# Relative attention: early position strips, units of a strip in three PSUM banks, and narrower scratch writes

## The edit

A strip is handled as two units, one for each of its matmuls (128 to 512 columns each, 640 together), in a ring of three PSUM banks: each unit has its own wait, its own matmul, its own copy and its own semaphore count. The content scores have two banks in place of three, with the softmax pipeline's depths `ahead` and `late` smaller. The DMA that writes a step's strips becomes four, one for each 32 partitions, and each writes only the 544 columns of a strip that the skewed read takes from those rows. Eight of the strips (two steps) are made before the value projection, the next four after the second group's projections, the last four of the 16 after the third's. The keys' stack is split ahead of the content queries' (`qv, k, qu` in place of `qv, qu, k`), with the waits to match. The reciprocal of the softmax sums is taken of 64 columns and then copied to 512, in place of one reciprocal that writes 512.

```diff
...
         self.idle = sb("idle", [P, S], F32R)
-        banks = [ctx.enter_context(nc.psum_tensor(f"bank{i}", [P, 512], F32)) for i in range(4)]
-        self.wide = [ctx.enter_context(nc.psum_tensor(f"wide{i}", [P, 1024], F32)) for i in range(2)]
-        self.bank = banks + [wide[:, at:at + 512] for wide in self.wide for at in (0, 512)]
+        self.bank = [ctx.enter_context(nc.psum_tensor(f"bank{i}", [P, 512], F32)) for i in range(8)]
         self.loaded = self.sem("consts_loaded")
...
         eng.wait_ge(*self.copied(max(range(0, self.count, len(self.turns)))))
-        eng.wait_ge(s.inverse, 1)
+        eng.wait_ge(s.inverse, 2)
         for q in range(self.tiles):
...
                 rows = self.sc[:, 0, 0:self.tiles * P].rearrange("p (n d) -> p n d", d=P // H)
-                eng.reciprocal(rows, self.sums.unsqueeze(2).to_broadcast([P, self.tiles * H, P // H])
-                               ).then_inc(s.inverse, 1)
+                eng.reciprocal(self.sums, self.sums).then_inc(s.inverse, 1)
+                eng.wait_ge(s.inverse, 1)
+                eng.tensor_copy(rows, self.sums.unsqueeze(2).to_broadcast([P, self.tiles * H, P // H])
+                                ).then_inc(s.inverse, 1)
             self.copy(eng, i - self.late)
...
     LINE = S + P
+    BLOCK = 32
     HIGHS = 4
-    P_BANKS, Q_BANKS, K_BANKS, V_BANK = (0, 1, 3, 5), (0, 1), (2, 2), 3
+    RING = (5, 6, 7)
+    P_BANKS, Q_BANKS, K_BANKS, V_BANK = (0, 1, 3, 5), (0, 1), (2,), 3
...
             v=lambda n, k: values[:, k, n, :], rows=lambda n: slice(n // 4 * 32, n // 4 * 32 + 32), share=4,
-            banks=(0, 1, 2), turns=(3, 4), av=(5,), acts=lambda q, lane: False, lag=0,
-            weights=[m.mat("ao")], bias="l0_bo", ot=ot, project=0, ahead=2, behind=0, late=4, sums=m.gates[0][:, 0:TB * H],
+            banks=(0, 1), turns=(3, 4), av=(2,), acts=lambda q, lane: False, lag=0,
+            weights=[m.mat("ao")], bias="l0_bo", ot=ot, project=0, ahead=1, behind=0, late=2, sums=m.gates[0][:, 0:TB * H],
             arrived=lambda step: self.landed(step), single=True)
...
     def wrote_at(self, w):
-        return self.wrote[w % self.STAGED], 16 * (w // self.STAGED + 1)
+        return self.wrote[w % self.STAGED], 16 * (P // self.BLOCK) * (w // self.STAGED + 1)
     def write(self, eng, w):
...
         last = (w + 1) * Stack.LANES
-        eng.wait_ge(self.s.pos_act, self.on_act(last))
-        eng.wait_ge(self.s.pos_dve, self.on_dve(last))
-        src = self.pb[:, w % self.STAGED].rearrange("p l n -> p (l n)")
-        eng.dma_start(self.scratch[w].rearrange("(p n) -> p n", p=P), src).then_inc(self.wrote[w % self.STAGED], 16)
+        eng.wait_ge(self.s.pos_act, 2 * self.on_act(last))
+        eng.wait_ge(self.s.pos_dve, 2 * self.on_dve(last))
+        rows = self.scratch[w].rearrange("(p l n) -> p l n", p=P, l=Stack.LANES)
+        for b in range(P // self.BLOCK):
+            mine, at = slice(b * self.BLOCK, (b + 1) * self.BLOCK), P - (b + 1) * self.BLOCK
+            eng.dma_start(rows[mine, :, at:at + S + self.BLOCK],
+                          self.pb[mine, w % self.STAGED, :, at:at + S + self.BLOCK]).then_inc(self.wrote[w % self.STAGED], 16)
     def order(self):
...
         return ([(self.p, g) for g in range(Stack.GROUPS)]
-                + [(stack, g) for g in range(Stack.GROUPS) for stack in (self.qv, self.qu, self.k)])
+                + [(stack, g) for g in range(Stack.GROUPS) for stack in (self.qv, self.k, self.qu)])
...
-        after(eng, self.s.split, j - self.HIGHS + 1)
+        after(eng, self.s.split, j - 1 if stack is self.qu else j - self.HIGHS + 1)
         stack.high(eng, g, self.bank_of(j), self.highs[:, j % self.HIGHS, :]).then_inc(self.s.high, 1)
...
     def split(self, eng, j):
...
-        eng.wait_ge(self.s.high, j + 2 if stack is self.qv else j + 1)
+        eng.wait_ge(self.s.high, j + 1)
         stack.split(eng, g, self.bank_of(j), self.highs[:, j % self.HIGHS, :]).then_inc(self.s.split, 1)
...
     def of_group(self, g):
...
     def early_of(self, g):
-        return range(g * Stack.LANES, (g + 1) * Stack.LANES)
+        return (range(0, 8), range(8, 12), range(12, 16), range(0))[g]
     def on_act(self, t):
...
-    def pos_copied(self, t):
-        return (self.s.pos_dve, self.on_dve(t + 1)) if self.first(t) and t % 2 else (self.s.pos_act, self.on_act(t + 1))
...
-    def window(self, t):
-        return self.m.wide[t % 2 if self.first(t) else 1]
+    def pos_copied(self, u):
+        t, half = divmod(u, 2)
+        if self.first(t) and t % 2:
+            return self.s.pos_dve, 2 * self.on_dve(t) + half + 1
+        return self.s.pos_act, 2 * self.on_act(t) + half + 1
...
+    def unit(self, t, half):
...
+        low = P * (t // Stack.LANES % TB + 1)
+        at, end = ((0, low), (low, self.LINE))[half]
+        return self.m.bank[self.RING[(2 * t + half) % 3]][:, 0:end - at], slice(at, end)
...
             eng.wait_ge(*self.wrote_at(w - self.STAGED))
-        eng.wait_ge(s.pos_ready, t + 1)
-        at = S - P * (w % TB + 1)
-        dst, src = self.pb[:, w % self.STAGED, lane, :], self.window(t)[:, at:at + self.LINE]
-        if dve:
-            eng.tensor_copy(dst, src).then_inc(s.pos_dve, 1)
-        else:
-            eng.activation(dst, src, ACT.Copy).then_inc(s.pos_act, 1)
+        for half in range(2):
+            eng.wait_ge(s.pos_ready, 2 * t + half + 1)
+            src, at = self.unit(t, half)
+            dst = self.pb[:, w % self.STAGED, lane, at]
+            if dve:
+                eng.tensor_copy(dst, src).then_inc(s.pos_dve, 1)
+            else:
+                eng.activation(dst, src, ACT.Copy).then_inc(s.pos_act, 1)
...
     def positions(self, eng, t):
...
             return
-        if self.first(t):
-            if t >= 2:
-                eng.wait_ge(*self.pos_copied(t - 2))
-        else:
-            eng.wait_ge(*self.pos_copied(t - 1))
         group, q = divmod(w, TB)
-        n, i, low, out = Stack.head(group, lane), q * P, P * (q + 1), self.window(t)
+        n, i, low = Stack.head(group, lane), q * P, P * (q + 1)
         queries, keys = self.padded(n, self.qv_pad), self.padded(n, self.p_pad)
-        eng.matmul(out[:, S - low:S], queries[:, i:i + P], keys[:, 1 + S - low:1 + S], start=True, stop=True)
-        up = self.LINE - low
-        eng.matmul(out[:, S:S + up], queries[:, i + 1:i + 1 + P], keys[:, 0:up], start=True, stop=True
-                   ).then_inc(self.s.pos_ready, 1)
+        for half, (first, key) in enumerate(((i, 1 + S - low), (i + 1, 0))):
+            u = 2 * t + half
+            if u >= 3:
+                eng.wait_ge(*self.pos_copied(u - 3))
+            out, at = self.unit(t, half)
+            eng.matmul(out, queries[:, first:first + P], keys[:, key:key + at.stop - at.start], start=True, stop=True
+                       ).then_inc(self.s.pos_ready, 1)
...
-            after(eng, s.split, (1, 2, self.of_group(0)[1] + 1, self.of_group(1)[1] + 1)[g])
+            after(eng, s.split, (1, 2, self.of_group(0)[2] + 1, self.of_group(1)[2] + 1)[g])
             project("q0", g, m.xt[:, :], self.Q_BANKS, s.q_ready)
-            after(eng, s.split, (3, self.of_group(0)[2] + 1, self.of_group(1)[2] + 1, self.of_group(2)[2] + 1)[g])
+            after(eng, s.split, (0, self.of_group(0)[1] + 1, self.of_group(1)[1] + 1, self.of_group(2)[1] + 1)[g])
             project("k0", g, m.xt[:, :], self.K_BANKS, s.k_ready)
...
                 eng.wait_ge(s.zero, 1)
-                eng.wait_ge(s.split, self.of_group(0)[0] + 1)
             for t in self.early_of(g):
+                if t % (Stack.LANES * TB) == 0:
+                    eng.wait_ge(s.split, self.of_group(0)[0] + 1)
                 self.positions(eng, t)
...
         eng.wait_ge(s.v_out, 1)
-        eng.wait_ge(*self.pos_copied(self.EARLY * Stack.LANES - 2))
         self.core.pe(eng, lambda i: self.positions(eng, i + self.EARLY * Stack.LANES))
```

## What the kernel has to compute

```python
def _relative_shift(pos_score):
    B, Hh, S1, S2 = pos_score.shape
    padded = jnp.concatenate([jnp.zeros((B, Hh, S1, 1)), pos_score], axis=-1)
    padded = padded.reshape(B, Hh, S2 + 1, S1)
    return padded[:, :, 1:].reshape(B, Hh, S1, S2)

content = (q + u_bias) @ k.T            # per head
pos     = _relative_shift((q + v_bias) @ p.T)
attn    = softmax((content + pos) * scale) @ v
```

## The kernel as it stood

| | before |
|---|---|
| median of 3 runs, us | 936.68 (932.51 to 946.85) |
| profiled execution, us | 936.38 |
| its span on the slowest core (core 6), us | 934.5 |
| spans of the 8 cores, us | 918.7 to 934.5 |
| busy on core 6: PE / DVE / ACT, us | 819.3 / 559.4 / 433.2 |
| scratch writes | 16 x 1280 KB, 9.4 us to landing |
| scratch reads | 16 x 1024 KB, 9.6 us to landing |

### Profiler output for the unedited kernel

The page is one execution under the profiler, slowest core; times in us unless marked ns, Lnnn a source line. Parts: engine busy times, 40 slices in busy tenths (PEclk is TensorE's granted clock), DMA queues, the critical chain, the costliest instruction groups (busy, mean ns, idle before and its releaser), DMA issues. The chain is left out here.

```text
span 934.5 us, 13770 instructions; the slowest of 8 cores (918.7 to 934.5 us)
## 1 busy us (share of the span) xinstructions
PE 819.3 (88%) x4613; PEld 582.3 (62%) x4613; DVE 559.4 (60%) x1415; ACT 433.2 (46%) x966; POOL 242.7 (26%) x290
## 2 busy tenths in 40 slices
PE   4789999876997999978988999879799988987978
PEld 2345655565883356656875775369567757854758
DVE  4457666643444776644437885464568857755944
ACT  2457676313660056627638661410376604215932
POOL 1000000002322634452319760032297500000000
PEclk9657777676998999997999999779799998985989
DMA  4199998204103300022022210000322002100001
GB/s 137 56 297 297 310 312 293 57 1 139 46 1 113 103 1 2 2 72 89 24 76 102 77 43 23 18 1 2 115 72 86 26 22 82 52 4 0 2 25 34
DMA packets 32103, 75.04 MB, mean 80 GB/s; under 512 B 5009, under 2 KB 16289, under 8 KB 29730
## 3 DMA queue, kind: packets, MB, share of 16 engines
q1 hardware_dynamic: 32034, 74.16, 25.5%
HBM read 53.05 MB, written 21.10 MB: 79 GB/s over the span
## 5 line engine op out<-in xcount | busy, mean ns | idle before, releaser
L75 PE MATMUL bank<-parts 128*128 128x512 f32 (+1 forms) x312 | 130.8, 419 | 25.6 <-ACT arena L601 8.8
L1257 ACT ACTIVATE arena<-arena,small 128x512 f32<-128x512 f32 (+3 forms) x160 | 103.7, 649 | 65.0 <-DVE small L1244 65.0
L79 PE MATMUL bank<-parts 128*128 128x512 f32 (+1 forms) x312 | 123.0, 394 | 0.0
L76 PE MATMUL bank<-parts 128*128 128x512 f32 (+1 forms) x312 | 122.8, 394 | 0.0
L218 POOL TENSOR_TENSOR rstd<-var,mhalf 128x4 f32<-128x4 f32 (+1 forms) x15 | 14.5, 969 | 412.6 <-DVE var L204 412.6
L1244 DVE CUSTOM_DVE_ANT_0 arena<-bank,arena 128x512 f32<-128x512 f32 (+3 forms) x112 | 65.9, 591 | 65.9 <-PE bank L1231 51.3
L75 PEld LDWEIGHTS bank<-parts 128*128 128x128 f32 x312 | 61.4, 197 | 50.6 <-issue 23.4
L79 PEld LDWEIGHTS bank<-parts 128*128 128x128 f32 x312 | 61.8, 198 | 13.0 <-DVE parts L683 0.6
L76 PEld LDWEIGHTS bank<-parts 128*128 128x128 f32 x312 | 61.9, 198 | 9.6 <-issue 1.0
L1323 PE MATMUL wide<-arena 128*32 128x128 f32 (+1 forms) x1088 | 60.4, 329 | 1.8 <-DVE arena L1303 1.6
L160 PE MATMUL wide<-idle 128*128 128x512 f32 x200 | 55.2, 437 | 6.8 <-POOLq L2451 6.8
(11 more groups left out here) (346 smaller groups left out, 1726.7 us busy)
## 6 DMA issues: line engine op xcount, KB each, us to landing
shift<-arena SPq DMA_DIRECT2D x16, 1280.0 KB, 9.4
arena<-shift SPq DMA_DIRECT2D x16, 1024.0 KB, 9.6
arena<-in_l_w SPq DMA_DIRECT2D x68, 192.0 KB, 3.9
arena<-in_l_w SPq DMA_DIRECT2D x16, 514.0 KB, 6.9
arena<-in_l_w SPq DMA_DIRECT2D x9, 384.0 KB, 3.4
arena<-in_l_qk SPq DMA_DIRECT2D x8, 258.0 KB, 2.7
stacks<-in_stacks SPq DMA_DIRECT2D x1, 1280.0 KB
arena<-in_l_w SPq DMA_DIRECT2D x9, 128.0 KB, 2.1
```

The source lines that it names most:

```text
L75: pe.matmul(out, wh, xh, start=start, stop=False)
L76: pe.matmul(out, wl, xh, start=False, stop=False)
L79: return pe.matmul(out, wh, xl, start=False, stop=stop)
L1257: eng.activation(sc, sc, ACT.Exp, scale=-1.0, bias=self.at(self.stats, i), accum_out=self.sum_of(i)).then_inc(s.exp, 1)
```

## Timing with the edit

Run time went down by 1.3%.

The changed kernel takes 925.24 us (median of 16 runs) against 938.69 us of the kernel before in the same runs. The ratio is 0.9872, with a 95% interval of 0.9841 to 0.9903: about 12 us, or 1.3%, faster. In some executions the cores of a die show a lower granted clock and take longer: the ratios here leave these out, the medians of run times do not, and the one trace of the kernel with `late` alone changed, further down, is of such an execution.

The account below looks back on a forecast made before the run. The prediction took DMA and ScalarE together to bound the first attention's loop. About 6.5 us from the loop, 4 from the early start and 2 from the reciprocal made about -12.5 us: 924 us, range 912 to 935.

Parts of the forecast that it names:

- the shallower score ring: First attention's scores: fewer score banks counted only as a possible cost, part of the slow case of some 940 us.
- DMA and ScalarE bind together: First attention's loop: with ScalarE's idle time mostly gone, DMA at 6.7 to 7.3 us a step and ScalarE set the pace.
- the 8.3% of bytes worth 0.45 us a step: First attention's loop: writing 544 of 640 columns moves 2.16 MB a step, not 2.36; 0.45 us less per step taken.
- The three banks take away most of ScalarE's idle time.: First attention's loop: three banks remove most of ScalarE's 29.3 us of waiting for TensorE before its strip copies.
- 14 steps at 0.45 us: First attention's loop, from 46 us to the last strip: the saving per step adds up to about 6.5 us.
- ScalarE at up to 7.2 us a step: First attention's loop: with up to 0.18 us for each further strip copy, ScalarE needs up to 7.2 us a step.
- The fixed part of a copy: ScalarE's strip copies: 0.07 us, from a line through 0.20 us for 128 columns and 0.705 us for 640.
- The early start, 4 us: Before the loop, 34 to 46 us: two steps of strips made ahead of the values fill about 4 us of DMA waiting.
- The reciprocal, about 2 us: End of first attention: the 3.35 us reciprocal becomes one of 64 columns and a copy, saving about 2 us.
- The risk in splitting the write: Strip writes: four of 32 partitions could run at 260 GB/s, 8.3 us a step, the kernel at some 940 us.

## Looking back

### Why the prediction was right in the total and wrong in its terms

**The total.** 924 us were forecast with a gain of about 12.5 us; 925.24 us were measured, a ratio of 0.9872 (0.9841 to 0.9903), or 12 us less. Most of the terms behind it did not hold, and the main cause was not among them. That the total came out is luck.

**The main cause: the lag of the copies, `late`, at 2 items in place of 4.** `late` says how many items VectorE's copies of the transposed exponentials, and the products with the values, lag behind the scores. With this one number changed in the old kernel, the ratio was 0.9815 (0.970 to 0.993), the whole of the gain as far as the interval tells. It works in three places, in medians over the 8 cores. The last strip copy starts at 148.9 in place of 155.4 us. From it to the last exponential it is 25.7 in place of 27.4 us; a step without strips fell from 5.98 to 4.98 us at the full granted clock. And behind the reciprocal one step of products is left in place of two: alone it saves 1.2 us there (11.4 against 12.6), together with the short reciprocal 5.6 us (7.0). The prediction read the smaller depths only as a possible cost ("the shallower score ring") and gave `late` no term. Its row was there to read: between 55 and 145 us VectorE sat idle before its sums, waiting for scores, for 26.2 us; with `late` at 2 alone it waited 0.0 us there.

**"DMA and ScalarE bind together", the 8.3% of bytes worth 0.45 us a step.** Wrong for the bytes. With all 640 columns written by one DMA again the changed kernel had a ratio of 0.9876 (0.9805 to 0.9947), no slower than with the narrow writes. And in the old kernel with `late` at 2 alone the same bytes moved at 311 GB/s from 50 to 150 us in place of 300 (medians of 8 cores), so 300 was not what the queue could do at most. The bound was inferred from a busy share of 0.93 to 0.96 and from a step time that matched bytes over rate; the rate followed the loop's pace. VectorE waited for the skewed reads for 5.4 us of the 90 from 55 to 145 us before, and 6.2 after the change.

**"The three banks take away most of ScalarE's idle time."** They did: its waits for TensorE before strip copies, from 55 to 145 us, fell from 25.5 to 10.4 us (21.0 with `late` at 2 alone). But it bought nothing beyond the lag: from the first content scores to the last strip copy the loop took 96.3 us before, 90.8 with `late` at 2 alone, and 91.6 with the whole change. So the two shares of the gain that the prediction gave to the loop, fewer bytes and freer banks, are not where it came from. (14 steps at 0.45 us are 6.3 us, not 6.5.)

**What paced the loop.** For much of the time TensorE at half its clock. From 125 to 140 us, at a granted clock of 0.50 (1.2 GHz), it is busy 15.00 of 15 us on a core before and on one after, and a step at this clock takes about 9.4 us in both kernels; near the start of the loop there is idle time at this clock too (12.73 of 15 us busy from 65 to 80 us before). At the full clock (2.4 GHz) a step with strips takes 6.4 us before, 6.3 to 6.5 with `late` at 2 alone, and mostly 5.8 to 6.1 with the units in three banks. Over 50 to 150 us the mean granted clock was 0.68 before, 0.67 with the short reciprocal alone, 0.75 with `late` at 2 alone, 0.77 with both, and 0.77 after the whole change (medians of 8 cores). So up to the last strip copy the lag helps less by a shorter step at one clock than by more steps at the high one. "TensorE: Matmul & The Clock Gate" in the Trainium skill, section "What's actually happening", says that the throttled state is the default and activity releases it. The traces agree in the order of events: on a core before, the clock fell after a stretch with gaps (busy 12.76 of 15 us from 110 to 125 us) and was full again (1.00 from 141 to 163 us) after TensorE had been busy 15.00 of 15 us. It is not that TensorE was idle less in all: over 50 to 150 us it was busy 89.6 us before and 90.3 with `late` at 2 alone. What in the smaller lag raised the clock was not isolated.

**ScalarE at up to 7.2 us a step.** Oversized. The second copy of a strip was allowed 0.18 us; two unit copies take 0.74 to 0.78 us together where one took 0.705, so it costs 0.04 to 0.08. At the full clock an item passes ScalarE without idle time in 1.34 us, 5.4 us for four, as the reading of the accumulator (0.19 us) overlaps the next instruction. With a step of 5.8 to 6.1 us ScalarE is then close to full, so that it binds there is not excluded. The fixed part of a copy was misread: 0.20 us for 128 columns is a quarter of four copies that overlap, one by itself takes 0.28 us, and the line through 0.28 and 0.705 has a fixed part of 0.17 us and not 0.07.

**The early start, 4 us.** Wrong. With four early strips per head group as before, the changed kernel had a ratio of 0.9887 (0.9833 to 0.994). The transfers did start sooner (DMA share 0.82 against 0.40 from 36 to 50 us, medians of 8 cores), but the loop itself started later: its first content scores at 61.9 us in place of 57.8, and at 59.6 with the early strips spread as before.

**The reciprocal, about 2 us.** Its size was off by a third: with this change alone it was 3.0 us between the reciprocal and the residual addition (9.6 against 12.6), too little to show in the whole time (0.9995, 0.9952 to 1.0039).

**The risk in splitting the write.** It did not come: the four writes of a step had landed 8.7 us after the issue of the first, the one wide write 9.0 us after its own (medians of 8 cores), and the loop took 7.6 us a step, not the 8.3 that an assumed rate of 260 GB/s gave. "DMA: Bandwidth & Descriptors" in the Trainium skill, section "Rules for kernel authors", advises against splitting a transfer by partitions, since the parts share the same engines. The runs agree in so far as four narrow writes gained nothing over one wide write (0.9872 against 0.9876); split writes of the same bytes were not tried.

**What stays open.** Units, three banks, `ahead` at 1, narrow writes and early strips together added nothing that shows to the lag and the short reciprocal: those two alone gave 0.9814 (0.9742 to 0.9886), all of it 0.9872 (0.9841 to 0.9903), and the intervals overlap. The units in three banks go with 0.3 to 0.6 us less a step at the full clock, and the later start of the loop costs 4 us; which of the parts does either was not tried apart, but for the early strips, which account for 2.3 of the 4 us. The whole does depend on the small lag: with `late` back at 4 the changed kernel, whose scores run one item ahead in two banks, took 1051.52 us, ratio 1.1057 (1.0829 to 1.1285).

### What to carry to other kernels

In a software pipeline whose engines each work in program order, the depth of each stage decides which engine waits where, and here one depth outweighed bytes and banks: list for every engine which item it works on while another does its long piece, and treat a depth in a diff as a term of the sum. A DMA share near 1 and a step time that equals bytes over rate are no proof of a DMA bound; look whether the rate is higher in another window, what waits for the DMA in the list of waits, and what TensorE's granted clock is there. Before an early start is priced, look at what it pushes back: here the loop's first scores came 4 us later. Take milestones over all cores before trusting the difference of two slowest ones.

### What the runs showed of the hardware beyond what was expected

- Issuing one 1280 KB write took SyncE 0.32 us; each of the four 272 KB writes took a median of 0.79 us (0.55 to 2.6), and the four of a step 2.7 to 5.4 us, on the 8 cores after the change. With one wide write in their place the kernel was no slower and no faster (0.9876 against 0.9872), so this time does not show in the whole.
- A reciprocal over 512 elements per partition took 3.35 us, one over 64 took 0.55 us, and a copy that spreads 64 to 512 took 0.43 us.
- A copy from PSUM of 128 columns by ScalarE took 0.28 us and one of 640 took 0.705 us when nothing ran beside them; two back to back, 640 columns together, took 0.74 to 0.78 us.
- In the same loop a step took about 9.4 us at the half granted clock and 6.4 us at the full one, so the share of time at either clock weighed more than any single term that was predicted.
